# Seven block products instead of eight for the output projections of two more slots of the last head

### Which function is being tuned?

```python
def ffn(x):                        # x: [B, 2048, 1024], H = 8 heads, E = 8 experts, P = 128
    gate_v, gate_o = top2_gates(x, sel_v_w), top2_gates(x, sel_o_w)        # [B, S, H, E]
    q, k = einsum('bsd,hpd->bhsp', x, q_w), einsum('bsd,hpd->bhsp', x, k_w)
    v = einsum('bshep,bshe->bhsp', einsum('bsd,hedp->bshep', x, v_w), gate_v)
    ctx = einsum('bhqk,bhkp->bqhp', softmax(q @ k.T / sqrt(P)), v)
    weighted = ctx[:, :, :, None, :] * gate_o[..., None]                   # [B, S, H, E, P]
    return einsum('bshep,hepd->bsd', weighted, o_w)                        # output projection

x = x + 0.5 * ffn(layernorm(x))
x = x + gated_linear_attention(layernorm(x))
x = x + 0.5 * ffn(layernorm(x))
```

### What does the change do?

The set of slots that use seven products grows from 1..27 to 1..29; only slots 30 and 31 stay direct. Slots 28 and 29 use the round keys of slot 27. The four weight differences of the last head are formed in slot 29's rounds (that is, while slot 28's outputs are due). T1, T2 and T4 go to the difference buffer WDF as in other heads; T3, which elsewhere overwrites the block B12, goes to the key buffer KH, idle in the last head, since the direct slots still need B12. What waits for a finished tile of X now waits for the products that write it.

```diff
--- before.py
+++ after.py
@@ -123,7 +123,7 @@
 }
 
 
-SEVEN = range(1, NSL - 4)
+SEVEN = range(1, NSL - 2)
 NSEV = len(SEVEN)
 
 PRODUCTS = (
@@ -142,7 +142,7 @@
 
 def seven_products(m):
 
-    if m == NSL - 5:
+    if m >= NSL - 5:
         at = {"n": 0.6, "g0": 4.8, "s0": 5.0, "t0": 7.0, "g1": 7.5, "s1": 11.0, "t1": 14.9}
         p0 = (6.3, 7.2, 8.1, 9.0, 9.9, 10.9, 11.9)
         p1 = (13.0, 14.4, 16.0, 16.9, 17.8, 18.7, 19.6)
@@ -170,6 +170,9 @@
         return [(10.0, ("diff", 0, "T1"), 0), (11.0, ("diff", 0, "T2"), 0), (13.0, ("diff", 0, "T4"), 0)]
     if n == 2:
         return [(1.4, ("diff", 0, "T3"), 0)]
+    if n == NSL - 3:
+        return [(1.2, ("diff", h, "T1"), 0), (1.4, ("diff", h, "T2"), 0), (3.0, ("diff", h, "T3"), 0),
+                (3.9, ("diff", h, "T4"), 0)]
     if q4 == 0 and 0 < h < H - 1:
         return [(15.6, ("diff", h, "T1"), 0)]
     if q4 == 1 and 0 < h < H - 1:
@@ -241,7 +244,7 @@
         placed += [(int(key), g) for key, g, _ in weight_differences(1)]
     else:
         placed = woven(n, [], [])
-        if n > NSL - 3:
+        if n - 2 not in SEVEN:
             for k, j in enumerate(range(5, 8)):
                 placed += [((0, 1, 2)[k], ("oh", n - 2, j)), ((1, 2, 3)[k], ("o", n - 2, j))]
         placed += [(3, ("turn", n - 1))]
@@ -504,6 +507,12 @@
                 return max(OC(f, ("w", m, tl % 2, k)) for k in (0, 1, 6))
             return OC(f, ("o", m, 2 * tl + 1))
 
+        def tile_added(f, i):
+            m = NSL - 4 + i // 4
+            if m in SEVEN:
+                return max(OC(f, ("w", m, i % 2, k)) for k in range(7) if PRODUCTS[k][3][0] == i % 4 // 2)
+            return OC(f, ("o", m, (i % 4) * 2 + 1))
+
         def before_pair(m, pair):
             return (m, 0) if pair else (m - 1, 1)
 
@@ -637,6 +646,8 @@
             if name in ("T1", "T2", "T4"):
                 k = ("T1", "T2", "T4").index(name)
                 return WDF[:, k * 2048:(k + 1) * 2048].rearrange("p (x c) -> p x c", x=4)
+            if name == "T3" and h == H - 1:
+                return KH[:, :].rearrange("p (x c) -> p x c", x=4)
             name = "B12" if name == "T3" else name
             half, dh = int(name[1]) - 1, int(name[2]) - 1
             return output_weights(f, h)[:, half * 4096:(half + 1) * 4096].rearrange(
@@ -746,9 +757,8 @@
                 if i == 4:
                     turn_context(1, NSL - 2)
                     spread_gates(1, NSL - 1)
-                q4, tl = i // 4, i % 4
                 end = (i + 1) * D - (512 if i == NT - 1 else 0)
-                sp.wait_ge(S.o_ev, OC(1, ("o", NSL - 4 + q4, tl * 2 + (1 if i < NT - 1 else 0))))
+                sp.wait_ge(S.o_ev, tile_added(1, i) - (1 if i == NT - 1 else 0))
                 S.y_out.on(sp.e.dma_start(y.ap()[:, i * D:end], X[:, i * D:end]))
 
 
@@ -965,7 +975,7 @@
                 if a in COMB:
                     pe.wait_ge(S.comb if a in ("S1", "S2") else S.comg, (SEV(f, m) * 2 + pair) * 2 + COMB[a])
                 if w in WDIFF:
-                    pe.wait_ge(S.tw, (f * (H - 1) + m // 4) * 4 + WDIFF[w])
+                    pe.wait_ge(S.tw, FH(f, m // 4) * 4 + WDIFF[w])
                 pe.wait_bank(freed, b)
                 first = k in (0, 1, 3)
                 for x in range(4):
@@ -1254,7 +1264,7 @@
                 if ln == 0:
                     act.wait_ge(S.ln_tp, max(0, i - 3))
                 elif i < 6:
-                    act.wait_ge(S.o_ps, slot_done(0, NSL - 5))
+                    act.wait_ge(S.o_ps, slot_done(0, NSL - 3))
                     if ln == 2:
                         wait_turned(act, 1, i + 6 if i > 3 else i + 12)
                 elif ln == 2 and i % 2 == 0:
@@ -1435,7 +1445,7 @@
                 if ln == 0:
                     dve.wait_ge(S.x_in[i], 1)
                 elif ln == 1:
-                    dve.wait_ge(S.o_ev, OC(0, ("o", NSL - 4 + i // 4, (i % 4) * 2 + 1)))
+                    dve.wait_ge(S.o_ev, tile_added(0, i))
                 else:
                     dve.wait_ge(S.wo_add, 2 * i + 2)
                 st = STATS[i % 2]
@@ -1610,7 +1620,7 @@
                 S.comb.on(v.tensor_tensor(tokens_part(name, pair), tokens_part(a, pair), tokens_part(b, pair), op))
 
             def weight_difference(f, h, name):
-                first = (f * (H - 1) + h) * 4
+                first = FH(f, h) * 4
                 a, b = {"T1": ("B12", "B11"), "T2": ("B22", "T1"), "T4": ("B21", "T2"), "T3": ("B22", "B12")}[name]
                 last = P.last(("fo0" if name == "T1" else "fo1", f, h))
                 for k in range(4):
@@ -1619,6 +1629,8 @@
                     dve.wait_ge(S.tw, first + WDIFF["T1"])
                     if h == 0:
                         dve.wait_ge(S.o_ps, slot_done(f, 0))
+                    elif h == H - 1:
+                        dve.wait_ge(S.s_ps, SL(f, NSL - 4) * NT)
                 elif h > 0:
                     dve.wait_ge(S.o_ps, OC(f, ("w", 4 * h - 1, 1, LAST_OF[name])))
                 if b in WDIFF:
```

### What does the profiler show before the change?

One profiled execution on the slowest core, in us unless ns is written; L12 is line 12 of the kernel. 1 busy time (PEld: TensorE's weight loads), 2 busy tenths in 40 slices (PEclk: granted clock), 3 DMA queues, 4 the chain that ended last, 5 costly groups with the idle time before them and its releaser, 6 DMA issues.

```text
span 2763.9 us, 52742 instructions; the slowest of 8 cores (2755.4 to 2763.9 us)
## 1 busy us (share of the span) xinstructions
PE 2678.4 (97%) x16359; PEld 1409.2 (51%) x16676; DVE 1973.2 (71%) x4520; ACT 874.0 (32%) x1492; POOL 654.8 (24%) x882
## 2 busy tenths in 40 slices
PE   6999999999999999998999999999999999999999
PEld 5445455555555555544665544555555555555554
DVE  5876867776777777565776687676778677777764
ACT  4122222222222222445664412222222222222233
POOL 2322223232222221320211032222323222222120
PEclk9999999999999999998999999999999999999999
DMA  9153434343334340571323315333334332334034
GB/s 181 26 88 66 68 64 74 66 71 64 57 61 71 62 73 33 100 113 35 39 25 43 52 20 88 67 68 65 72 66 73 62 70 48 71 62 73 34 83 156
DMA packets 206892, 187.31 MB, mean 68 GB/s; under 512 B 120992, under 2 KB 194208, under 8 KB 198432
## 3 DMA queue, kind: packets, MB, share of 16 engines
q0 software_dynamic: 132224, 84.98, 24.9%
q1 hardware_dynamic: 72896, 96.03, 11.7%
q10 hardware_dynamic: 1504, 2.92, 0.3%
HBM read 245.47 MB, written 8.91 MB: 92 GB/s over the span
## 4 chain that ended last, share of the span: by engine, by line
PE 90%; DVE 3%; issue 2%; DMA 2%; ACT 2%; SPq 0%; DVEq 0%; ACTq 0%; POOL 0%; POOLq 0%
PE psp L870 74%; PE pbt L870 8%; PE psb L870 8%; DVE ARN L1810 1%; DMA GFMH<-fsel_t 1%; DMA XN<-WDF 1%; DMA QKW<-fk_t 1%; ACT QH L1394 0%; DMA X<-x 0%; SPq L710 0%; DVE ARN L1591 0%; DVE X L1645 0%; ACT WDF L1264 0%; DVE VH L1717 0%; ACT CTXH L1336 0%
## 5 line engine op out<-in xcount | busy, mean ns | idle before, releaser
L1645 DVE TENSOR_TENSOR X<-psp,X 128x512 f32<-128x512 f32 x756 | 515.0, 686 | 109.6 <-PE psp L870 100.1
L1336 ACT ACTIVATE EXPT<-psb 128x512 bf16<-128x512 f32 x512 | 305.5, 597 | 883.7 <-PE psb L870 828.2
L1567 DVE SCALAR_TENSOR_TENSOR VACC<-psp,GTM,VACC 128x128 f32<-128x128 f32 x1536 | 438.6, 342 | 165.9 <-PE psp L870 162.3
L1336 ACT ACTIVATE CTXH<-psb 128x512 bf16<-128x512 f32 x512 | 305.7, 599 | 703.2 <-PE psb L870 600.7
L870 PE MATMUL psp<-WA,XN 128*128 128x512 bf16 (+1 forms) x2013 | 415.8, 353 | 3.6 <-DVE X L1634 0.7
L870 PE MATMUL psp<-WB,XN 128*128 128x512 bf16 x1251 | 298.4, 379 | 2.5
L870 PE MATMUL psp<-ARN,XN 128*128 128x512 bf16 x1250 | 296.7, 379 | 2.9 <-DVE VACC L1567 0.6
L870 PEld LDWEIGHTS psp<-WA,XN 128*128 128x128 bf16 x2048 | 200.4, 98 | 175.0 <-issue 3.4
L1564 DVE TENSOR_SCALAR VACC<-psp,GTM 128x128 f32<-128x128 f32 x512 | 155.3, 344 | 140.3 <-PE psp L870 134.7
L870 PE MATMUL psp<-XN,QKW 128*128 128x512 bf16 x1006 | 244.5, 381 | 7.5 <-ACT QH L1394 5.5
L870 PE MATMUL psp<-WB,ARN 128*128 128x512 bf16 x865 | 210.4, 381 | 5.0 <-DVE ARN L1591 3.6
(11 more groups left out here) (182 smaller groups left out, 3451.9 us busy)
## 6 DMA issues: line engine op xcount, KB each, us to landing
ARN<-gsc SPq DMA_DIRECT2D x64, 1024.0 KB, 5.9
WA<-fv POOLq DMA_DIRECT2D x96, 128.0 KB, 3.8
WB<-fo POOLq DMA_DIRECT2D x96, 128.0 KB, 4.1
ARN<-fo POOLq DMA_DIRECT2D x96, 128.0 KB, 3.8
ARN<-fv POOLq DMA_DIRECT2D x80, 128.0 KB, 3.6
WB<-fv POOLq DMA_DIRECT2D x80, 128.0 KB, 3.2
WA<-fo POOLq DMA_DIRECT2D x64, 128.0 KB, 3.7
y<-X SPq DMA_DIRECT2D x15, 512.0 KB, 7.7
```

Source lines behind the costliest of these rows:

```text
L1336: S.es.on(act.e.activation(ES(r), BS[r % 2], AF.Exp, scale=SCALE_FFN))
L1567: S.vacc.on(v.scalar_tensor_tensor(acc, part, gcol, acc, ALU.mult, ALU.add))
L1645: S.o_ev.on(v.tensor_tensor(x, PSB[BANK["w", m, pair, chain]], x, ALU.add))
```

### How long did it take before?

| | before |
|---|---|
| time, median of 3 runs | 2897.89 us (2763.73 to 3288.19) |
| the profiled execution's own time | 2765.85 us |
| its span, slowest core (all: 2755.4 to 2763.9) | 2763.9 us |
| granted TensorE clock, mean of each core | 0.992 to 0.994 |
| TensorE matmuls busy | 2678.4 us (97%), x16359 |
| VectorE busy | 1973.2 us (71%), x4520 |
| ScalarE busy | 874.0 us (32%) |
| GpSimd busy | 654.8 us (24%) |

### What happened to the run time?

About level: a run takes 0.22% more time than it did.

| | before | after |
|---|---|---|
| median, all runs | 2764.18 us (14 runs) | 2771.61 us (14 runs) |
| fastest run | 2762.14 us | 2767.45 us |
| ratio of undisturbed runs | | 1.0022, 95% interval 1.0013 to 1.0031 |
| profiled execution | 2765.85 us | 2772.49 us |
| spans of the cores | 2755.4 to 2763.9 us | 2752.9 to 2770.9 us |

The kernel became slower by 0.22%, about 6 us (0.0022 x 2764), although TensorE executes 32 matmuls fewer. In some executions of either kernel the cores of one die run at a lower granted clock and the time is 2812 us and more; ratios are of the other, undisturbed ones.

What follows compares the result with a forecast made beforehand. The prediction took TensorE, busy 97% of the span, to bound both feed-forward passes. Its terms, -0.8 - 0.8 + 2.5 = about +1 us on an undisturbed 2764 to 2766 us, gave 2765 us, range 2755 to 2778 us.

Steps and rivals of the forecast that it cites:

- 8 groups fewer, 6.9 us off TensorE: Both passes, slots 28 and 29: 14 groups of four matmuls replace 16 per slot, at 0.86 us a group.
- The weight differences hold back the gating, and TensorE waits 2.9 us instead of 0.5: Slot 29: four differences between normalization and first gating stretch VectorE's 5.2 us to 7.6 us, so gating comes 2.4 us later.
- waits of banks in each product slot: TensorE waits for banks, about 0.5 us in each product slot, added to the wait for the gating.
- The sum of waits forecast for slots 29 to 31, 5.8 us: TensorE's waits per pass after the change, 3.4 + 1.0 + 1.4 us, against about 3.2 us before.
- Each pass gains 0.8 us: 3.4 us saved less 2.6 us of waits: Each feed-forward pass: matmul saving of 3.4 us less added TensorE waits in slots 29 to 31, before the statistics' stalls.
- the forecast's other terms: Per pass, apart from the weight differences: 3.4 us of matmuls saved, and bank waits of about 0.5 us a product slot.
- The statistics in slot 30 of the first pass cost 2.5 us: Layer-norm statistics of 6.0 us join some 16 us of VectorE work in a 20.5 us slot; estimated stalls 2.5 us.
- The sum: Whole kernel: -0.8 - 0.8 + 2.5 = about +1 us, called no change, with 0.96 chance of staying within 2%.

### Why was the prediction wrong?

The forecast was no change: +1 us, 2765 us, in a range of 2755 to 2778 us. The measured median of 2771.61 us lies in the range, but the kernel became slower beyond what the measurement leaves open, by 0.22% (0.13 to 0.31), about 6 us. So "no change" was missed: the forecast's sum was too low by some 5 us.

**Main cause.** VectorE is the engine that pays for the seven products, and in the last head what it has to do for them makes it late for TensorE. The four weight differences of the head (1.22 us each) stand in one slot ahead of additions and gating that TensorE waits for: with them left out, the stretch from slot 28's normalization to the last gating fell in the second pass from 90.08 to 86.73 us, so they cost 3.35 us a pass, which is all that 16 fewer matmuls save (3.4 us). In the first pass the layer-norm statistics share slot 30 with the 14 additions of a product slot and stand before some of them: with the statistics of four tiles read from 16 columns, that pass's stretch fell from 93.70 to 90.46 us on the best cores, 3.2 us. With the differences left out and the statistics read narrowly the kernel took 2758.54 us, 0.24% less than before. The net of the change on the best cores is therefore +0.07 us in the second pass and +3.3 us in the first.

**Where the steps stand.**

- *8 groups fewer, 6.9 us off TensorE.* Borne out (the 1.03 us for four matmuls is 1.02 in the timeline): with both costs taken away 3.1 and 3.3 us came back in the two passes on most cores, 6.4 us.
- *The weight differences hold back the gating, and TensorE waits 2.9 us instead of 0.5.* Right in kind and near in size (2.41 us). But the forecast placed only the gating behind the differences. Two of them, T1 and T2, also stand before the addition that frees the bank for the last product of slot 27, and that is a second wait of 1.60 us. I had allowed about 0.5 us for waits of banks in each product slot; they are 0.48 us in slot 28 and 0.20 us in slots 29 and 30 of the second pass. The sum of waits forecast for slots 29 to 31, 5.8 us, came near what the trace has by luck, as its parts did not (1.60 + 2.41 + 0.20 + 0.49 + 0.20 + 0.72 = 5.6 us).
- *Each pass gains 0.8 us: 3.4 us saved less 2.6 us of waits.* Missed: the second pass lost 0.07 us. Of the 2.6 us, 2.4 were the price of the differences (2.9 - 0.5). Measured by leaving them out, that price is 3.35 us: the wait of 1.60 us, 1.50 us of the wait for the gating (which falls from 2.41 to 0.91 us), and 0.25 us that is in neither wait. The rest held: without the differences the second pass gains 3.28 us, and the forecast's other terms give 3.4 - 0.2 = 3.2 us.
- *The statistics in slot 30 of the first pass cost 2.5 us.* Right in kind: late additions hold banks, and three waits of 3.58 us together stand there. But the reason given, 22 us of work in a slot of 20.5 us, was too simple: the trace has 20.8 us of VectorE work and 3.5 us of idle time in a slot of 24.3 us. The statistics of a tile, 1.5 us, stand in the queue before an addition that frees a bank. The size was 3.2 us or a little more, as the narrow statistics still took some 2 us of VectorE.
- *TensorE's clock.* It was taken as constant. On three of eight cores in the first pass and one in the second it fell to half for some 3 us around the end of the wait of 2.41 us, 1.5 us each time. The Trainium skill, TensorE: Matmul & The Clock Gate, Part 1, says that a clock gate lets fewer pulses through when the array has been idle. The trace agrees: 1.87 us for four matmuls after the waits, 1.02 us before.
- *The sum.* 0.9 us too low in each pass, 0.7 us on the statistics, and the clock left out: +1 us became +3.4 us on the best cores and +4.3 us on the mean of all. The rest is outside that stretch. Over the ten undisturbed executions after and 17 before, the mean of the eight cores' spans rose by 4.7 us (2758.8 to 2763.4), close to the 4.3 us. The slowest core, which is the metric, rose by 6.5 us (2762.4 to 2768.9), because the cores of one execution lie further apart, 12.5 us from the fastest to the slowest instead of 7.3 on average. In the profiled execution the slowest core (2770.9 us) was not one that lost most in the stretch (94.17 and 90.08 us); its mean granted clock was 0.991, that of the fastest (2752.9 us) 0.995, which by estimate makes 25 and 14 us of lost clock in the whole kernel. Why the cores drew apart stays open.

The failed step is the size of what VectorE costs TensorE. The differences were priced at 2.4 us a pass and cost 3.35, because a second wait of 1.60 us in front of slot 27's last product was not seen. The statistics were priced at 2.5 us and cost 3.2, and the slow clock behind the waits and the spread of the cores were left out. All lie on the same side, so that a sum of nearly equal terms looked like a tie.

### What carries over to other kernels?

Trading matmuls for additions pays only in stages where the other engine is not made late by them; here a product slot has 14.8 us of VectorE work in 21.1 us, and 6 us of statistics on top is already too much. A fixed cost such as the weight differences is better spread over slots and placed where nothing that TensorE needs stands behind it in the same queue, though no run here moved it. Look not only at the operation whose data are wanted, but at each addition that frees a bank. Applying the scheme to slot 28 alone pays about the same fixed cost for half of the saving (1.3 us a pass slower here). When the latest arrival is taken away, another may be close behind: without the differences, a transfer of the context held the same gating by up to 1.5 us in the first pass.

### What did the runs show of the hardware that was not expected?

- After the change TensorE waited 1.60 us and some 5 us later 2.41 us, at the same place on all cores of one execution, and then ran about 3 us at half clock on some of them and not on others: 3 of 8 cores in the first pass, 1 of 8 in the second. It costs 1.5 us more than the wait itself. With the differences left out it fell on one core, after a single long wait of 2.46 us, and with the statistics read narrowly as well on one, after waits of 0.69 and 1.82 us. In the kernel before, whose longest wait there is 1.36 us, it fell there on no core in either pass.
- VectorE's operations with two inputs in SBUF took longer where GpSimd ran its sums beside them: the sum S2 takes 0.42 us alone and 1.19 us or more beside them, and the normalization took 3.12 us instead of 0.69. The Trainium skill, GPSIMD Engine Reference, 1. Specifications, lists GpSimd's SBUF interfaces as shared with VectorE; these rows agree.
- GpSimd's own queue can delay the sums: with the differences left out it stood 6.59 us before a weight transfer in the first pass of one core, and on two cores TensorE then waited 1.5 and 1.8 us for S3 or S4.
